# Splitting the linear-key transposes and reordering the first slots of an attention and channel-mix block

**Profile.** How to read it: one execution, slowest core, us unless ns; L and a number is a source line. 1 busy time by engine, 2 the same in 40 slices (tenths; PEclk the granted TensorE clock), 3 DMA queues, 4 the chain that set the end, 5 groups by cost and what they waited for, 6 DMA issues and landing times.

```text
span 126.7 us, 2949 instructions
## 1 busy us (share of the span) xinstructions
PE 118.1 (93%) x934; PEld 92.1 (73%) x934; DVE 98.8 (78%) x325; ACT 93.2 (74%) x193; POOL 85.0 (67%) x101
## 2 busy tenths in 40 slices
PE   6999979999699999999999999999999999999950
PEld 2445856697487976798589968797679868986940
DVE  0597999799968898679957996889864986679673
ACT  1548868997588788896889788878889683978240
POOL 5276347999874995769594987499576638468061
PEclk9999999999999999999999999999999999999995
DMA  3998430024030430214020602030021102100202
GB/s 109 278 127 114 151 109 8 0 61 129 0 88 3 84 103 8 80 48 142 5 83 11 166 10 82 9 103 1 9 77 56 53 0 83 26 0 0 85 0 83
DMA packets 12208, 8.18 MB, mean 65 GB/s; under 512 B 2081, under 2 KB 10786, under 8 KB 12194
## 3 DMA queue, kind: packets, MB, share of 16 engines
q1 hardware_dynamic: 10672, 6.80, 20.9%
q10 hardware_dynamic: 1522, 1.20, 3.8%
HBM read 5.36 MB, written 2.11 MB: 59 GB/s over the span
## 4 chain that ended last, share of the span: by engine, by line
PE 75%; DVE 14%; issue 4%; POOL 3%; ACT 1%; DVEq 0%; POOLq 0%; ACTq 0%
PE ps L993 11%; PE ps L1023 10%; PE ps L985 6%; PE ps L906 5%; PE ps L868 4%; PE ps L964 4%; PE ps L1012 4%; PE ps L974 4%; PE ps L931 4%; PE ps L903 3%; PE ps L904 3%; PE ps L956 3%; PE ps L899 3%; PE ps L1002 3%; PE ps L943 2%
## 5 line engine op out<-in xcount | busy, mean ns | idle before, releaser
L343 POOL TENSOR_TENSOR lqs<-qb,lqs 32x512 fp32r<-32x512 f32 x8 | 10.5, 1309 | 13.0 <-ACT lqs L705 11.1
L993 PEld LDWEIGHTS ps<-a,v 128*128 128x128 f32 x128 | 14.9, 192 | 3.3 <-issue 3.3
L993 PE MATMUL ps<-a,v 128*128 128x128 f32 x128 | 16.4, 282 | 0.0
L1023 PE MATMUL ps<-wo,gated 128*128 128x128 f32 x128 | 15.7, 276 | 0.1
L332 POOL TENSOR_TENSOR Z<-s,cst 64x512 f32<-64x512 f32 x7 | 9.6, 1376 | 8.5 <-ACT s L693 8.5
L1023 PEld LDWEIGHTS ps<-wo,gated 128*128 128x128 f32 x128 | 14.9, 192 | 0.3 <-issue 0.3
L530 DVE TENSOR_TENSOR gated<-ps,g 128x512 f32<-128x512 f32 x14 | 9.0, 686 | 6.9 <-PE ps L1002 6.9
L366 POOL TENSOR_TENSOR rest<-ffn,xb 128x512 f32<-128x512 f32 x8 | 10.2, 1279 | 5.4 <-DVE ffn L538 4.5
L735 ACT ACTIVATE v<-ps 128x512 f32<-128x512 f32 x16 | 9.4, 595 | 6.0 <-PE ps L943 5.2
L295 POOL TENSOR_TENSOR rstd<-var,mhalf 128x8 f32<-128x8 f32 x7 | 11.6, 1656 | 2.8 <-DVE var L442 1.8
L903 PE MATMUL ps<-xhi,whi 128*128 128x512 f32 x24 | 12.9, 538 | 0.3 <-issue 0.3
(11 more groups left out here) (102 smaller groups left out, 313.8 us busy)
## 6 DMA issues: line engine op xcount, KB each, us to landing
X<-in_x SPq DMA_DIRECT2D x7, 256.0 KB, 4.0
Q<-ratio_rows SPq DMA_DIRECT2D x7, 256.0 KB, 3.4
out_y<-Y SPq DMA_DIRECT2D x7, 256.0 KB, 2.5
lqs<-lqs ACTq DMA_DIRECT2D x8, 64.0 KB, 1.9
ratio_rows<-qT SPq DMA_DIRECT2D x28, 0.5 KB
w<-in_weights SPq DMA_DIRECT2D x1, 320.0 KB, 10.9
w<-in_weights SPq DMA_DIRECT2D x1, 288.0 KB, 4.1
row<-in_rows ACTq DMA_DIRECT2D x1, 192.0 KB, 6.3
```

The source lines that it names most:

```text
L343: pool.tensor_tensor(lqs[QK:2 * QK, :], qb[0:QK, :], lqs[0:QK, :].bitcast(F32), ALU.subtract).then_inc(lq_ready, 1)
L993: pe.matmul(p_att[:, c, tile(t)], v[:, t, c * P:(c + 1) * P], a2[:, t, :], start=(t == 0), stop=False, skip_group_check=True)
L1023: last = pe.matmul(bank[:, tile(t)], gated[:, c, tile(t)], wo[:, c, :], start=False, stop=(c == EC - 1), skip_group_check=True)
```

**Old kernel.**

| | us |
|---|---|
| median of three runs | 128.84 |
| the profiled execution | 128.48 |
| its span | 126.7 |
| TensorE matmuls busy | 118.1 (93% of the span) |
| VectorE busy | 98.8 (78%) |
| ScalarE busy | 93.2 (74%) |
| GpSimd busy | 85.0 (67%) |
| slot 0: first scores to the next unit's | 14.84 to 29.74 |
| slot 1 | 29.74 to 44.61 |
| slot 2 | 44.61 to 58.32 |

**Computes.**

```python
def attn(x):                                  # G = 64, heads of width 32
    x = _ln(x, ln1_w, ln1_b)
    qk, v = _silu(x @ Wqk.T + bqk), _silu(x @ Wv.T + bv)
    heads = qk[..., None, :] * gamma + beta
    quad_q, lin_q, quad_k, lin_k = map(_rope, (heads[..., i, :] for i in range(4)))
    ...                                       # all split into groups of 64 tokens
    attn = relu(einsum('bgid,bgjd->bgij', qq, qkk) / G + bias) ** 2
    quad_out = einsum('bgij,bgje->bgie', attn, vg)
    lin_kv = einsum('bgnd,bgne->bde', lk, vg) / n
    lin_out = einsum('bgnd,bde->bgne', lq, lin_kv)
    out = _silu(x @ Wg.T + bg) * (quad_out + lin_out)
    return _ln(out @ Wo.T + bo, ln2_w, ln2_b)

def ffn(x):
    x_prev = x shifted by one token
    xr, xk = mu_r * x + (1 - mu_r) * x_prev, mu_k * x + (1 - mu_k) * x_prev
    return sigmoid(xr @ W_r.T) * (square(relu(xk @ W_k.T)) @ W_v.T)

xn = _layernorm(x)
return x + attn(xn) + ffn(xn)
```

**Change tried.** The transposes of the linear keys, four on VectorE in each unit, are called in two parts with other work between them. On TensorE the head takes the row product first, then the transposes of the input, then the column products, and there are four warm-up matmuls fewer. On VectorE the statistics of unit 1 are called in two halves, and `output_means` moves from slot 0 to the head, between the variances of unit 1 and the first `Z`. On GpSimd the first residual, the first square and the second rotary input move to the head, and from slot 1 on the rotary input stays where it was.

```diff
@@ -26,7 +26,7 @@
 BLOCK = 32
 HT = NT // 2
 MAX_REL = 32
-WARM = 13
+WARM = 12
 EPS = 1e-5
 
 
@@ -382,12 +382,15 @@
                 pool.tensor_scalar(heads[:, h * QK:(h + 1) * QK], cst[:, C_HEADEYE:C_HEADEYE + QK],
                                    vec[:, V_HEADS + h:V_HEADS + h + 1], None, ALU.mult
                                    ).then_inc(heads_built, 1)
+            residuals(0)
             rstds(1)
             half_ratios(1)
             ratios(1)
             steps(0)
             pool.wait_ge(mix_ready, 2)
             low_queries(0, step_ready, 1)
+            squares(0)
+            rotary_inputs(1)
 
             for u in range(units):
                 if u + 2 < units:
@@ -398,17 +401,19 @@
                 if u + 2 < units:
                     shifts(u + 2)
                     half_ratios(u + 2)
+                if u and u + 1 < units:
+                    rotary_inputs(u + 1)
                 if u + 1 < units:
-                    rotary_inputs(u + 1)
                     steps(u + 1)
                 if u + 2 < units:
                     ratios(u + 2)
-                squares(u)
-                if u == 0:
-                    residuals(0)
-                    pool.wait_ge(xb_ready, 1)
+                if u:
+                    squares(u)
                 if u + 1 < units:
-                    low_queries(u + 1, kact_ready, u + 1)
+                    if u:
+                        low_queries(u + 1, kact_ready, u + 1)
+                    else:
+                        low_queries(1, q_ready, 2)
                     rests(u)
 
             rests(final)
@@ -420,10 +425,10 @@
 
         @block.vector
         def _(dve):
-            def stats(n):
+            def stats(n, tiles=range(NT)):
                 if n:
                     wait_input(dve, n)
-                for t in range(NT):
+                for t in tiles:
                     if n == 0 and t % HT == 0:
                         dve.wait_ge(first_loaded[t // HT], 16)
                     dve.bn_stats(st[:, t, :], X[n % NX][:, t, :]).then_inc(stats_ready, 1)
@@ -503,13 +508,14 @@
                                          in1=xnT[:, :, 0:SEQ], op0=ALU.mult, op1=ALU.add
                                          ).then_inc(mix_ready, 1)
 
-            def linear_keys(u):
-
-                dve.wait_ge(heads_done, u + 1)
-                if u:
-                    dve.wait_ge(kv_done, u)
+            def linear_keys(u, quarters):
+
+                if quarters[0] == 0:
+                    dve.wait_ge(heads_done, u + 1)
+                    if u:
+                        dve.wait_ge(kv_done, u)
                 by_token = p_heads[3 * QK:P, :].rearrange("p (t q j) -> p q t j", q=P // BLOCK, j=BLOCK)
-                for q4 in range(P // BLOCK):
+                for q4 in quarters:
                     dve.transpose(lk[q4 * BLOCK:(q4 + 1) * BLOCK, :, :], by_token[:, q4, :, :]
                                   ).then_inc(lk_ready, 1)
 
@@ -599,10 +605,12 @@
             wide_columns()
             normalize(0)
             split_weights()
+            stats(1, (0, 1))
+            low_part(0)
             column_biases()
-            stats(1)
-            low_part(0)
+            stats(1, (2, 3))
             variances(1)
+            output_means()
             dve.wait_ge(s_ready, 1)
             dve.wait_ge(cst_loaded, 16)
             dve.tensor_tensor(Z[0:2 * QK, :, :], s[:].rearrange("p (b n) -> p b n", b=NB),
@@ -612,25 +620,27 @@
             flip_ratios(1)
             normalize(1)
             transposed_mixed()
-            linear_keys(0)
+            linear_keys(0, (0, 1, 2))
             mix(0)
 
             for u in range(units):
                 if u == 0:
                     low_part(1)
+                    linear_keys(0, (3,))
                     stats(2)
                     variances(2)
                     rescale(1)
-                    output_means()
                     low_kv(0)
                 else:
                     if u + 2 < units:
                         stats(u + 2)
                         variances(u + 2)
                     out_norm(u - 1)
-                    linear_keys(u)
+                    linear_keys(u, (0, 1))
                     if u + 1 < units:
                         low_part(u + 1)
+                    linear_keys(u, (2, 3))
+                    if u + 1 < units:
                         rescale(u + 1)
                     output(u - 1)
                     low_kv(u)
@@ -870,7 +880,6 @@
 
             def column_products():
                 pe.wait_ge(vec_loaded, 16)
-                pe.wait_ge(w_loaded, 16)
                 b = vec[:, V_LN1B:V_LN1B + 1]
                 for c in range(EC + 1):
                     at = W_G + c * P if c < EC else W_QK
@@ -879,6 +888,7 @@
 
             def row_product():
                 pe.wait_ge(ln1b_ready, 1)
+                pe.wait_ge(w_loaded, 16)
                 pe.wait_ge(bv_loaded, 16)
                 pe.wait_ge(setup_pool, 5 + NB)
                 pe.matmul(p_row, ln1b_wide[:], w[:, W_V:W_V + E], start=True, stop=False)
@@ -1025,12 +1035,10 @@
                     last.then_inc(o_done, 1)
 
             warm_up()
-            column_products()
             row_product()
             pe.wait_ge(ident_loaded, 16)
-            keep_warm(1, (6,))
             transposes(0)
-            keep_warm(2, (6,))
+            column_products()
             pe.wait_ge(w_split, 2)
             project_qk(0)
             project_gate(0)
```

**Predicted.** TensorE was taken to bound the kernel from the second unit on, VectorE the head and slot 1. Sum: 128.84 + 4.7 (wait for weights) - 2.3 (given back) + 1.0 (clock) = 132.2 us, range 130.4 to 134.2.

**Effect.** Change in run time: +8.4%.

The changed kernel takes 139.78 us (median of four runs, 139.27 to 141.69) beside 130.07 us for the kernel before on the same chips; the ratio is 1.084, with a 95% interval of 1.074 to 1.093. It is slower, by about 10 us. The profiled execution took 139.27 us with a span of 137.3 us, 10.6 us more than before.

What follows compares the result with a forecast made beforehand.

Steps and rivals of the forecast that it cites:

- the head, put at 4.7 and 1.0 us: Head: VectorE's wait for the output weights moves xk by +4.7 us; a fall of TensorE's clock adds 1.0 us.
- slot 0, put at a gain of 0.25 us: Slot 0: some 0.25 us given back, part of the 2.3 us given back together.
- The step that failed: Slots 1 to 5: low part of x 0.70 us earlier gives back 1.13 us in slot 1, 0.9 in slots 2 to 5.
- The clock: Before the first heads: TensorE idle about 5 us, its clock falls; up to 2 us, 0.8 hidden, put at 1.0.
- The strongest other way: Head: weights land by 11 us, nothing paid, 2.3 us gained: 126.5 us; chances: within 2% 0.28, faster 0.05.

**Why the prediction was wrong.**

The direction was right: the prediction said 132.2 us, slower, and named the head as the cause. The size was not: 139.8 us lie far outside its 130.4 to 134.2.

*The main cause, which the prediction did not have.* Some 6.4 of the 10.6 us are lost in slots 1 to 6. There VectorE's four products `Y` (the output's last step) were held up by GpSimd's products `Z` (the rotary input) and `step` (for the mixing of neighbouring tokens), because with the transposes split `Z` starts ahead of the third `Y`. With the transposes made whole again the changed kernel took 131.89 us; with the split kept, but `Z` made to wait for the `Y`, 131.30 us; and the split put alone into the kernel before took 139.28 us. Without the blocking the time thus lies inside the forecast's range; that it lies so close to 132.2 us is in part luck, because two errors of opposite sign meet there: in the change itself the head, put at 4.7 and 1.0 us, cost 3.4, and slot 0, put at a gain of 0.25 us, lost 0.88.

The step that failed is the one that booked the split as given back: 1.13 us in slot 1, 0.47 against 0.24 us at the third projection matmul in slots 2 to 5, 2.3 us in all. The waits that it counted went, the one in slot 1 without the split as well: with the transposes whole slot 1 took 13.45 us instead of 14.87. But the prediction priced the low part as if only TensorE depended on when it comes. An earlier low part lets the projection, then ScalarE's `s`, then GpSimd's `Z` come earlier, from 4.77 us after the slot's first scores to 4.53, while the first `Y` moved from 3.92 to 4.04 us. Before, the last `Y` was ahead of `Z` by 0.06 us. The four `Y` then took 2.96 us instead of 1.13, VectorE's low part of kv (the product of linear keys and values), which follows them, was late, and TensorE stood idle 1.34 us for it in each of slots 2 to 5.

In the traces the two kinds of product exclude each other: a `Y`, with both inputs in SBUF, took 1.39 us instead of 0.35 behind a `Z` of 1.26; `Z` took 1.41 behind a `Y`; the low part of kv, with one input in PSUM, took its 0.87 us beside a GpSimd product as without. The Trainium skill has this as a rule, on its page "SBUF — State Buffer", sections "Who interferes with whom" and "SBUF: two separate sides": a VectorE instruction with two inputs in SBUF contends with a GpSimd instruction that reads SBUF, and whoever starts first has the shared port for the whole instruction while the other stands still. The traces agree as to who is held up; of the 0.28 us for which the `Y` still ran, `Z` lost 0.15. In the kernel before the sign of it was there to be read, `Z` at 1.41 us in slots 1 to 5 where 1.26 is its length alone, as in slot 6, and the prediction did not read it.

*The head.* That the reductions of the output weights would wait for the second block of weights and hold back the first `Z` was right; the term was over-sized. The prediction had the weights at 15.2 us, `Z` at 16.1 and `xk` at 20.7. They landed at 13.7, `Z` began at 14.53 and `xk` at 19.10: +3.1 us instead of +4.7, and +3.4 to the first scores. With the reductions back in slot 0 the kernel took 136.06 and 136.75 us with TensorE's clock at 1.00 throughout, some 3 us less than the change with its clock at 0.97 to 0.98; how much of this is the wait and how much the clock stays open.

*The clock.* The prediction put 1.0 us on a fall of TensorE's clock while it stands before the first heads. It stood there 1.73 us at the full clock. The clock did fall, but earlier, in the first projections; the first `s` was still ready at 12.15 us, ahead of the weights, so in this execution the fall cost nothing. In the profiled executions of two other kernels with the same head it came as forecast. With the wait added on GpSimd, TensorE stood 3.89 us before the first heads, the clock was at 0.50 from 16 to 20 us, and the first scores came at 21.00 instead of 18.23 us (0.3 us of it by later weights). With the transposes whole it stood 2.13 us, the clock was at 0.52 from 16 to 18 us, and they came at 19.84. At the end of slot 0 they were 2.15 and 0.88 us behind the change. So the term was no mistake in kind; in this execution of the change it did not fall due.

*Slot 0.* A gain of 0.25 us was forecast; it is 0.88 us longer. By the trace TensorE waits 1.3 us for ScalarE's value biases, and ScalarE had waited 1.05 us for a GpSimd product that now stands behind the square and the rotary input. Slot 0 took 15.05 to 15.78 us in all kernels with the new orders, 14.90 and 14.92 in two without. But the order on GpSimd was not undone alone, so this cause is read, not shown.

*The strongest other way* (the weights land by 11 us, 126.5 us) did not happen. But with the wait for the weights and the blocking both taken away the kernel took 128.09 us, 0.7% less than before: the gains that the prediction counted in the slots are real (2.4 us in slots 1 to 6, of which the split gave 1.0, the 0.25 us in each of slots 2 to 5), but about 1.4 us are lost again in the head and slot 0.

**What to carry to other kernels.**

Where two engines that can hold each other up start within a tenth of a us of each other, order is part of the schedule: before something is moved earlier, follow what it releases to its end, and look for instructions that the new start will meet; one that takes longer than where nothing runs beside it, even by 0.15 us, marks the place (here `Z`, 1.41 us in five slots and 1.26 in the sixth). If the order matters, state it with a wait: here a wait added on GpSimd made each of slots 2 to 5 1.6 us shorter. And before an operation goes to an earlier place, look up when its data lands.

**What the runs showed of the hardware that was not expected.**

The hold is a whole instruction long and is dealt out again and again: with the split alone put into the kernel before, three `Y` of 0.34 us took 1.42, 1.27 and 1.12 us in one slot, beside four GpSimd products in a row. A full slot took 13.70 us where the `Y` started 0.06 us ahead of `Z`, and 15.05 us where `Z` was 0.03 us ahead of another `Y`.

TensorE's granted clock fell somewhere in the head in the traces of all five kernels with the new order of its first work and fewer idle matmuls, and in none of the three with the old order. The windows view shows it for 10 to 12 us (length, busy time of each engine, the granted clock, DMA share, GB/s), first before, then after:

```profile
10.00:12.00 2.00, 1.75 (x8) 1.12 (x7) 1.16 (x6) 1.62 (x4) 1.60 (x1) 1.00 0.84 104
```

```profile
10.00:12.00 2.00, 2.00 (x5) 1.55 (x6) 0.63 (x7) 0.53 (x1) 1.82 (x2) 0.50 0.35 106
```

It is 1.00 of the full 2.4 GHz before and 0.50, so 1.2 GHz, after, in a stretch in which TensorE is busy; ahead of it the engine had stood 1.00 us for the column biases. A projection matmul then took 0.63 us instead of 0.40. In another run of the same order, the one with the wait added on GpSimd, the clock was still at 1.00 here after the same 1.00 us, so the idle time alone does not settle it; there it fell later, to 0.50 from 16 us, after TensorE had stood 3.89 us.
